# The scatter of a batch's eight record groups, one transfer per slot of a later batch instead of eight in a row

## The diff under test

For batches 0 to 5 the eight transfers of batch b-2 are issued in slots 0 to 7 of batch b, each when the products of the slot before have ended (`pv_done`), between GpSimd's other work for batch b; the wait for all eight to land then stands ahead of `modulate2`. Before, all eight went out at the end of batch b-1's part of GpSimd's program. The transfers themselves are the same; batches 6 and 7 are still scattered in a row, after the last batch's part and at the end.

```diff
-            def scatter(b):
-
-                hold(pool, rows_ready, b.n + 1)
-                for k in range(K_TOP):
-                    for t in range(TT):
-                        pool.indirect_dma_start(out=routed_dram, out_offset=bass.IndirectOffsetOnAxis(ap=row_u[:, k, t:t + 1], axis=0),
-                                                in_=rec[b.par][:, k, t, :], in_offset=None).then_inc(scattered, 16)
+            def scatter_rows(b, i):
+
+                k, t = i // TT, i % TT
+                pool.indirect_dma_start(out=routed_dram, out_offset=bass.IndirectOffsetOnAxis(ap=row_u[:, k, t:t + 1], axis=0),
+                                        in_=rec[b.par][:, k, t, :], in_offset=None).then_inc(scattered, 16)
+
+            def rows_scattered(b):
+
                 pool.wait_ge(scattered, BATCH_ROWS * (b.n + 1))
                 pool.sem_inc(rows_free, 1)
+
+            def scatter_in_slots(b, slots):
+
+
+                for i in slots:
+                    if i == 0:
+                        hold(pool, rows_ready, b.n + 1)
+                    pool.wait_ge(pv_done, SLOTS * (b.n + 2) + i)
+                    scatter_rows(b, i)
+
+            def scatter(b):
+
+                hold(pool, rows_ready, b.n + 1)
+                for i in range(K_TOP * TT):
+                    scatter_rows(b, i)
+                rows_scattered(b)
...
             def body(b, first, last):
+                if b.const >= 2:
+                    scatter_in_slots(b.plus(-2), range(0, 2))
                 if b.const < B - 2:
                     rstd(mv1, ve1, var1_ready, rstd1, rstd1_ready, stats1_ready, b.plus(2))
+                if b.const >= 2:
+                    scatter_in_slots(b.plus(-2), range(2, 5))
                 if not first:
                     rstd(mv2, ve2, var2_ready, rstd2, rstd2_ready, stats2_ready, b.plus(-1))
+                if b.const >= 2:
+                    scatter_in_slots(b.plus(-2), range(5, 8))
+                    rows_scattered(b.plus(-2))
                 if not first:
                     modulate2(b.plus(-1))
                 residual(b)
                 if b.const < B - 2:
                     split_qk(pool, b.plus(2), 0)
                     split_qk(pool, b.plus(2), 1)
-                if not first:
-                    scatter(b.plus(-1))
 
             batches(body)
+            scatter(B_LAST.plus(-1))
```

More of the change, by code:

```diff
@@ L685, in modulate2 @@
                 pool.tensor_scalar(home[:], home[:], float(T), None, ALU.add).then_inc(home_ready, 1)
+            def scatter_rows(b, i):
[3 more added lines that the diff above has]
+            def rows_scattered(b):
+                pool.wait_ge(scattered, BATCH_ROWS * (b.n + 1))
+                pool.sem_inc(rows_free, 1)
+            def scatter_in_slots(b, slots):
[4 more added lines that the diff above has]
+                    scatter_rows(b, i)
             def scatter(b):
                 hold(pool, rows_ready, b.n + 1)
-                for k in range(K_TOP):
-                    for t in range(TT):
-                        pool.indirect_dma_start(out=routed_dram, out_offset=bass.IndirectOffsetOnAxis(ap=row_u[:, k, t:t + 1], axis=0),
-                                                in_=rec[b.par][:, k, t, :], in_offset=None).then_inc(scattered, 16)
-                pool.wait_ge(scattered, BATCH_ROWS * (b.n + 1))
-                pool.sem_inc(rows_free, 1)
+                for i in range(K_TOP * TT):
+                    scatter_rows(b, i)
+                rows_scattered(b)
             pool.wait_ge(setup_pool, 4)
```

## The computation

```python
h = _layernorm(x) * (1 + ca) + sa
x = x + ga * attention(h)                    # 16 heads of 8, softmax over 512 tokens
h = _layernorm(x) * (1 + cb) + sb
logits = h @ router_w.T + routing_bias
probs = sigmoid(logits)
scores, indices = top_k(probs, 2)            # two experts per token
scores = scores / sum(scores)
routed = sum over the two experts e of scores[e] * down_e(silu(gate_e(h)) * up_e(h))
x = x + gb * (shared_ffn(h) + routed)
```

## The kernel as it stood

| what | value |
|---|---|
| time, median of 3 (lowest to highest) | 728.68 us (724.27 to 731.09) |
| time of the profiled execution | 723.38 us |
| its span | 721.6 us |
| PE busy | 642.8 us (89%) |
| DVE busy | 517.3 us (72%) |
| ACT busy | 410.7 us (57%) |
| POOL busy | 262.2 us (36%) |
| POOL, `routed` scatters (L692) | 64, busy 63.3 us, 989 ns each |
| the chain that ended last | PE 68%, DVE 14%, ACT 6%, issue 5%, DMA 4% |
| share of software DMA of 16 engines | 3.5% |

### Its profile

One profiled execution on the slowest core, in us unless ns is written; L12 is line 12 of the kernel. 1 busy time (PEld: TensorE's weight loads), 2 busy tenths in 40 slices (PEclk: granted clock), 3 DMA queues, 4 the chain that ended last, 5 costly groups with the idle time before them and its releaser, 6 DMA issues.

```text
span 721.6 us, 11593 instructions
## 1 busy us (share of the span) xinstructions
PE 642.8 (89%) x3693; PEld 303.2 (42%) x3693; DVE 517.3 (72%) x1104; ACT 410.7 (57%) x846; POOL 262.2 (36%) x309
## 2 busy tenths in 40 slices
PE   5788999998998999799899989989998998888845
PEld 2332333333232333233233322322365788787841
DVE  5569779895887689588778868867267855564517
ACT  3145777765775577477558757657833345354420
POOL 4230041514325152432515233043164165666540
PEclk9679999998999799899989999999999999999978
DMA  3622231222232033222312212200601222222228
GB/s 95 163 52 69 80 101 49 73 76 85 63 92 92 21 101 91 66 64 85 99 30 75 73 59 62 66 31 15 183 27 45 57 78 71 77 73 74 73 67 301
DMA packets 50064, 56.92 MB, mean 79 GB/s; under 512 B 10281, under 2 KB 39243, under 8 KB 50004
## 3 DMA queue, kind: packets, MB, share of 16 engines
q1 hardware_dynamic: 42648, 43.11, 21.3%
q0 software_dynamic: 4320, 8.47, 3.5%
q10 hardware_dynamic: 3036, 4.61, 2.0%
HBM read 38.36 MB, written 17.92 MB: 78 GB/s over the span
## 4 chain that ended last, share of the span: by engine, by line
PE 68%; DVE 14%; ACT 6%; issue 5%; DMA 4%; another core or an unknown queue 1%; SPq 1%; POOL 0%; ACTq 0%; DVEq 0%; POOLq 0%
PE st L1423 15%; PE pv L1434 15%; PE mx L1408 13%; PE st L1623 9%; DVE neg_max L989 6%; ACT pt L780 3%; PE misc L1301 2%; PE mx L1567 2%; PE misc L1328 2%; PE misc L1632 2%; PE pv L1632 2%; PE misc L1334 1%; DMA even_qk<-k_parts 1%; DVE ln L946 1%
## 5 line engine op out<-in xcount | busy, mean ns | idle before, releaser
L780 ACT ACTIVATE pt<-st 128x512 f32<-128x512 f32 x496 | 282.3, 598 | 141.9 <-PE st L1423 113.2
L989 DVE TENSOR_REDUCE neg_max<-mx 128x2 f32<-128x1024 f32 x248 | 295.8, 1216 | 78.0 <-PE mx L1408 68.5
L1434 PE MATMUL pv<-pt,vs 128*32 128x512 f32 x1024 | 141.2, 625 | 0.3 <-ACT pt L780 0.3
L1423 PE MATMUL st<-even_qk 74*128 74x512 bf16 x256 | 91.9, 399 | 12.2 <-issue 7.6
L727 POOL DMA_INDIRECT results<-qs,home_u x71 | 77.5, 1092 | 60.7 <-ACT qs L909 41.5
L1423 PE MATMUL st<-qs,ks 74*128 74x512 bf16 x240 | 84.8, 395 | 11.9 <-issue 7.2
L692 POOL DMA_INDIRECT routed<-rec,row_u x64 | 63.3, 989 | 65.2 <-DVE row_u L1069 36.8
L1408 PE MATMUL mx<-even_qk 72*128 72x512 bf16 x240 | 76.0, 399 | 7.0 <-DMA even_qk<-k_parts 3.5
L1408 PE MATMUL mx<-ks,qs 72*128 72x512 bf16 x256 | 79.1, 391 | 2.7 <-DVE neg_max L989 2.4
L398 POOL TENSOR_TENSOR qk_r<-qk_f,qk_parts 128x512 f32<-128x512 f32 x15 | 17.5, 1164 | 121.4 <-DVE qk_parts L390 121.3
L1235 DVE TENSOR_TENSOR vs<-vs,st 128x256 f32<-128x256 f32 x71 | 29.7, 418 | 44.3 <-ACT vs L904 35.0
(11 more groups left out here) (199 smaller groups left out, 841.0 us busy)
## 6 DMA issues: line engine op xcount, KB each, us to landing
ks<-routed SPq DMA_DIRECT2D x71, 65.0 KB
even_qk<-q_parts SPq DMA_DIRECT2D x48, 96.0 KB
qs<-q_parts SPq DMA_DIRECT2D x48, 96.0 KB
ks<-k_parts SPq DMA_DIRECT2D x48, 96.0 KB
even_qk<-k_parts SPq DMA_DIRECT2D x42, 96.0 KB
q_parts<-qk_parts SPq DMA_DIRECT2D x21, 128.0 KB
k_parts<-qk_parts SPq DMA_DIRECT2D x7, 384.0 KB
x_in<-L_attn_x SPq DMA_DIRECT2D x8, 256.0 KB, 3.3
```

What stands on the lines that cost most here:

```text
L780: act.activation(pt[n % 2][:, hh, :], score_bank(b, n, hh), ACT.Exp, scale=SCALE).then_inc(exp_done, 1)
L989: dve.tensor_reduce(neg_max[g % 2][:, hh, 2 * half:2 * half + 2], mx_bank[half][:], AX_X, ALU.max, negate=True).then_inc(mx_free, 1)
L1423: pe.matmul(score_bank(b, n, hh), ks[b.par][0:STACK, h, j * P:(j + 1) * P], qs[b.par][0:STACK, h, :], start=True, stop=True).then_inc(st_f ...
L1434: last = pe.matmul(pv_bank[32 * hh:32 * (hh + 1), :], vs[b.par][:, j, HG * g + hh, :], pt[n % 2][:, hh, :], start=(n % Y_SLOTS == 0), stop ...
```

## Timing with the edit

The edit saved 5.5% of the run time.

The changed kernel took 686.68 us (681.92 to 691.09, four runs) against 726.47 us (723.59 to 731.09, four runs) of the kernel before in the same comparison: ratio 0.9451, 95% interval 0.9394 to 0.9508. The span of the profiled execution went from 721.6 to 683.7 us.

What follows compares the result with a forecast made beforehand. TensorE was taken to bound the attention batches. From 728.7 us, 35 us for six spread bursts came off and 3 us for single transfers that still disturb went back on, giving 697 us, range 684 to 718.

Steps and rivals of the forecast that it cites:

- The bound: Attention batches: TensorE bounds them, busy nearly all the time at full clock between scatters; the scatter is off the chain by data.
- The step that counted: Scatter bursts of eight: harm needs several transfers in flight, as TensorE is busy 6.81 of 7 us during the first ones.
- a seventh row of eight: Scatter: the change spreads six bursts of eight transfers, and the seventh burst stays; no time was put on it.
- The price of a row: Scatter bursts: idle TensorE plus lost clock, 7.3 and 4.6 us for two bursts; six at the mean of 5.9 give 35 us.
- The 3 us taken off for single transfers that still disturb: Spread scatter transfers: each alone still disturbs the engines a little, so the gain is reduced by 3 us.
- The price of the change: GpSimd, in order: `modulate2` waits behind the eighth transfer, starting near 323 instead of 319.56 us; TensorE doesn't wait for `rec`.
- The slack: TensorE's read of `rec` at 327.29 us: first half ready near 325.6 us, leaving 1.7 us.
- The way in which it could have ended slower: Six batches: stalls stay, late `rec` blocks TensorE in slot 10 by 1 us each, 736 us; slower by over 1%: 0.06.

## Looking back

### Why the prediction was right, and where its terms were off

The main cause of the measured 39.8 us is that a row of eight indirect transfers, issued 0.30 us after one another by GpSimd in an attention batch, stops TensorE, ScalarE and VectorE for some microseconds, and that TensorE's clock then drops. The change broke six such rows apart. With the changed kernel's eight transfers put back in a row, at slot 3, where nothing else of the change was undone, the kernel took 728.28 us, the time of the kernel before (725.28 us, ratio 1.002); with two rows of four it took 686.74 us, the time of the change. A row of eight is not enough by itself: the rows of batches 6 and 7, which both kernels send in a row after the attention batches, leave the clock at 1.00, and during that of batch 6 TensorE is busy for 9.90 of 9.97 us.

- The bound. The forecast took TensorE as the bound of the attention batches at full clock, and the scatter as off the chain by its data. That held: in the changed kernel TensorE is busy 27.10 of 28 us over a batch's first 28 us, at clock 1.00.
- The step that counted, that the harm needs several transfers close together and not one. It was read from the first 7 us of a row, in which TensorE was busy 6.81 us at full clock. It held and is now shown for the attention batches: spread, or in rows of four, the transfers cost nothing measurable. The forecast named no other condition, though, and there is one. It said that a seventh row of eight stays; two stay, those of batches 6 and 7, and neither stops the engines in that way. The sum has no term for them, so the forecast time didn't suffer.
- The price of a row. Two rows were priced from the stretches around them, at 7.3 and 4.6 us, and the mean of 5.9 us taken for all six: 35 us. Between the first and last row assignment the kernel lost 36.9 us, 6.15 us per row. The term was 2 us too small because two rows stood for six, and two errors in it partly cancel: at the mean of the two rows the forecast had 15.3 us of lost clock and 20.4 us of idle TensorE, where the traces have 18.7 and 18.2 us. That the sum came so near is in part luck.
- The 3 us taken off for single transfers that still disturb. This is the term that was wrong. No such disturbance is seen; no wait without a known releaser is left between 100 and 530 us. With 36.9 us and no deduction the sum would have been 728.7 - 36.9 = 691.8 us. The remaining 5 us to 686.68 us are 1.0 us of span outside that stretch, 2.2 us by which the median of the kernel before was lower in the comparison than its first three runs said, and 1.9 us within the scatter of runs (681.92 to 691.09 us).
- The price of the change, GpSimd's in-order program. It was forecast that `modulate2` would start about 3.4 us later and TensorE still find `rec` ready. It starts 2.8 us after its data are there (layer norm done at 299.03 us, start at 301.82 us), of which 1.51 us are the wait for the eighth transfer, and `rec` is ready about 2.4 us before it is read. No wait came of it. The slack had been put at 1.7 us.
- The way in which it could have ended slower, that the stalls stay because the row isn't what stops the engines, is refuted: the same row of eight in another place, added to the changed kernel in five batches, brought 40.9 us back.

About half of what a row costs is clock, not standing (18.7 of 36.9 us). In the kernel before, between 100 and 560 us, the granted clock fell below full only after the stalls, to 0.66 in the stretch from 360 to 370 us, that is a mix of the two levels of 1.2 and 2.4 GHz, while TensorE was busy 8.49 of 10 us. The Trainium skill, "TensorE: Matmul & The Clock Gate", What's actually happening, says that the half-rate state is the default and that activity lifts it; the trace agrees, since the clock fell each time after the engine had stood still and was back after some microseconds of work.

What inside the chip stops the engines isn't settled. It is not the bytes (8 instead of 520 per record: 727.5 against 727.58 us), not the number of records (16 instead of 128: 730.49 us), and not that GpSimd is busy (eight multiplications, 8.87 us together, in the same place: 688.12 us). The load on the DMA engines isn't enough to explain it either: the row of batch 5, which cost time, and that of batch 6, which didn't, ran beside DMA shares of 0.14 and 0.15, though the five rows beside shares of 0.38 to 0.41 kept TensorE idle longer. What is left is something that each indirect transfer has once, whatever its size, that can be absorbed for four of them but not for eight, and that bites in the attention batches but not in the feed-forward part. What the attention batches add to it is open; no run was made on this. Signals between the engines are the suspect, because ScalarE and VectorE sat waiting up to 4.13 us for results whose matmuls had long been issued. One thing that fits was not tested: the Trainium skill, "DMA: Bandwidth & Descriptors", Why a DMA increments its semaphore by 16 and not by 1, says that in GpSimd's kind of transfer all 16 engines post an increment whatever the shape. The run with 16 records agrees as far as it goes, as it waited for the same 128 increments per row, received them, and cost the same within the scatter. Whether it is the count of transfers or the time over which they follow one another, about 10 us for eight and 5 us for four, wasn't separated either.

### What to carry to other kernels

A DMA that is off the critical path can still stop the compute engines: when TensorE, ScalarE and VectorE fall idle together with no releaser that the profile knows, and the clock drops behind it, look at what GpSimd issued in the microseconds before. Issue indirect transfers one at a time between other work, or in groups of up to four (the size tried here), and hang them on a progress semaphore of the bounding engine. Making them smaller did not help here; making them fewer wasn't tried. Before you price such a row, look at every place where it stands: here six of eight rows cost time, all in the attention batches, and two cost nothing of the kind. When such a dip is priced, count the lost clock beside the idle time, and sum over all its occurrences.

### What the runs showed of the hardware that was not expected

- In the attention batches eight indirect transfers in a row cost 6.15 us of the whole kernel each time in the kernel before, and 8.2 to 8.8 us when they were added later in a batch, while four in a row at the same 0.30 us distance cost none. Eight in a row at the same distance after the attention batches (520.39 to 530.36 us) left TensorE busy for 9.90 of 9.97 us at full clock.
- The cost didn't fall with size: 532 KB, 8 KB or 67 KB per row (8 x 128 x 520, 8 x 128 x 8 and 8 x 16 x 520 bytes) gave 727.58, 727.5 and 730.49 us. GpSimd's time for one transfer hardly falls either, 0.96 us for 128 records and 0.85 us for 16.
- GpSimd's interval of a transfer ends well before the data are there: the last of a row ended at 297.06 us and the wait for landing at 299.51 us, 2.44 us later. The Trainium skill, "Perfetto Trace Analysis", DMA Instruction — SWDGE (GPSIMD), says that the profiled end is that of descriptor generation and not of the movement; the trace agrees.
